# Attention and expert kernel: query products moved to the end of the half batch before, latents modulated earlier

## The edit

From batch 2 on, the query product of each half is issued one half earlier, behind the value products, so that the order of the second half is logits, weighted values, keys, values, queries, and that of the first half logits, keys, output projection, values, queries. The conversions of the queries (`q_hi`, `q_lo`) move to the start of the half that follows. `modulate` stands on DVE between the two `inverse_sums` of the first half and no longer behind the first probability transpose; `kv_hi` stands on ACT behind the second `normalise` and no longer behind the fourth. Two waits guard bank 4: a query product of the second half (H = 1) waits for the low part of the weighted values that lay there (`v_ol`), and the weighted values of H = 1 wait until the newest queries were read (`v_q`). Batches 0 and 1 keep most of their old order. The diff, with the plumbing of the `second` and `last` flags cut:

```diff
@@ scalar @@
             def half_0(b, par, first=False, second=False, last=False):
-                if first:
+                if not second:
                     q_hi(h + 1, 1)
                 exps(h, b, 0, 0)
-                if not first:
+                if second:
                     q_hi(h + 1, 1)
                 k_hi(h + 1, 1, 0)
...
                     normalise(h, 0, p)
-                    if not last and p == (1 if first else HP - 1):
+                    if not last and p == (HP - 1 if second else 1):
                         kv_hi(b + 1, 1 - par)
...
             def half_1(b, par, first=False, final=False):
                 h = 2 * b + 1
+                if not first and not final:
+                    q_hi(h + 1, 0)
                 exps(h, b, 1, 0, final)
...
                 exps(h, b, 1, 3, final)
-                if not final:
+                if first:
                     q_hi(h + 1, 0)
@@ vector @@
                 inverse_sums(h, 0)
-                if first:
+                if not second and not last:
                     modulate(b + 1, 1 - par)
                 inverse_sums(h, 1)
                 if not first and not second:
                     residual(b - 2)
                 transpose_blocks(h, 0, 0)
-                if not first and not last:
+                if second:
                     modulate(b + 1, 1 - par)
...
             def half_1(b, par, first=False, second=False, final=False, norm=True):
                 h = 2 * b + 1
-                for g in range(2):
-                    row_max(h, g)
+                row_max(h, 0)
+                if not first and not final:
+                    q_lo(h + 1, 0)
+                row_max(h, 1)
...
                 inverse_sums(h, 1)
+                if first:
+                    q_lo(h + 1, 0)
                 if not final:
-                    q_lo(h + 1, 0)
@@ tensor @@
             def q_unit(h, b, H, par):
-                if H == 0 and not early(h, 4):
-                    pe.wait_ge(v_ol, h - 2)
+                if H == 1 and not early(h, 5):
+                    pe.wait_ge(v_ol, h - 3)
...
             def times_v(h, b, H, par, final=False):
+                    if H == 1 and not (isinstance(h, int) and h + 4 > HALVES):
+                        pe.wait_ge(v_q, h + 4)
...
             def half_0(b, par, first=False, second=False, last=False):
                 logits(h, 0)
-                if not first:
+                if second:
                     q_unit(h + 1, b, 1, par)
...
                     v_unit(h, 0, par, tile)
+                if not first and not last:
+                    q_unit(h + 2, b + 1, 0, 1 - par)
...
             def half_1(b, par, first=False, final=False):
                         k_unit(h + 1, b + 1, 0, 1 - par, i)
-                    q_unit(h + 1, b + 1, 0, 1 - par)
+                    if first:
+                        q_unit(h + 1, b + 1, 0, 1 - par)
...
                     v_unit(h, 1, par, tile, final=final)
                 if final:
                     output_projection(b - 1)
+                elif not first:
+                    q_unit(h + 2, b + 1, 1, 1 - par)
```

More of the change, by code:

```diff
@@ L673, in tail_hi, with half_0 @@
                 tokens_hi(act, XT, PS[:, TOK_LAST[n], :], 2 * n, 2).then_inc(a_xth, 1)
-            def half_0(b, par, first=False, last=False):
+            def half_0(b, par, first=False, second=False, last=False):
                 h = 2 * b
-                if first:
+                if not second:
                     q_hi(h + 1, 1)
                 exps(h, b, 0, 0)
-                if not first:
+                if second:
                     q_hi(h + 1, 1)
@@ L715, in half_1, with batch @@
                         v_all(h, 1, par, tile)
-            def batch(b, par, first=False, last=False):
-                half_0(b, par, first, last)
+            def batch(b, par, first=False, second=False, last=False):
+                half_0(b, par, first, second, last)
                 half_1(b, par, first, last)
@@ L747, in _ @@
             batch(0, 0, first=True)
-            batch(1, 1)
+            batch(1, 1, second=True)
             batch(2, 0)
@@ L1139, in last_projection, with half_0 @@
                        lambda m, c: wo[m][:, HP * H + c, :], range(HP)).then_inc(t_out, 1)
-            def half_0(b, par, first=False, second=False):
+            def half_0(b, par, first=False, second=False, last=False):
                 h = 2 * b
@@ L1172, in half_1 @@
                     output_projection(b - 1)
+                elif not first:
+                    q_unit(h + 2, b + 1, 1, 1 - par)
             def batch(b, par, first=False, second=False, last=False):
-                half_0(b, par, first, second)
+                half_0(b, par, first, second, last)
                 half_1(b, par, first, last)
```

## The computation

```python
x = layer_norm(ctx, ln1_w, ln1_b)                          # 128 x 256 per batch
lat = layer_norm(layernorm(x_in), ln2_w, ln2_b)
lat = lat * (1.0 + scale[:, None, :]) + shift[:, None, :]  # "modulate"
q = einsum('bld,ed->ble', lat, Wq)
k, v = split(einsum('bld,ed->ble', concat((x, lat)), Wkv), 2)
w = softmax(einsum('bhqd,bhkd->bhqk', q * s, k * s))
out = einsum('bhqk,bhkd->bhqd', w, v)                      # then heads are joined
x = x_in + einsum('ble,de->bld', out, Wo)
# then x = x + shared_expert(layernorm(x)) + routed_experts(layernorm(x))
```

## The kernel as it stood

| | before |
|---|---|
| median of 3 runs | 681.28 us (680.77 to 681.95) |
| profiled execution: its time, its span | 684.3 us, 682.6 us |
| PE busy | 669.3 us, 98% of the span |
| PEld busy | 621.9 us, 91% |
| DVE, ACT, POOL busy | 69%, 63%, 40% |
| PE busy, DVE busy, ACT busy from 220 to 280 us | 60.0, 49.3, 49.6 of 60 us |
| the same from 0 to 40 us (start-up) | 34.5, 29.7, 27.3 of 40 us |

### One profiled run, no edit

The page is one execution under the profiler, slowest core; times in us unless marked ns, Lnnn a source line. Parts: engine busy times, 40 slices in busy tenths (PEclk is TensorE's granted clock), DMA queues, the critical chain, the costliest instruction groups (busy, mean ns, idle before and its releaser), DMA issues. The chain is left out here.

```text
span 682.6 us, 17829 instructions
## 1 busy us (share of the span) xinstructions
PE 669.3 (98%) x5891; PEld 621.9 (91%) x5892; DVE 471.7 (69%) x972; ACT 432.4 (63%) x1170; POOL 270.4 (40%) x428
## 2 busy tenths in 40 slices
PE   8889999999999999999999999999999999999997
PEld 7779999899899999998999988898899999999997
DVE  5887878877877877787788657466645786444443
ACT  3897888888878788788888874532434554222222
POOL 1753334243242342433465641047420454424333
PEclk9989999999999999999999999999999999999999
DMA  7544455555455455455446432103667999888870
GB/s 278 167 139 111 139 148 140 125 142 156 118 143 153 120 146 146 124 141 150 135 124 172 124 94 94 54 1 95 184 210 238 322 341 286 256 265 259 259 243 5
DMA packets 77934, 111.74 MB, mean 164 GB/s; under 512 B 28732, under 2 KB 45758, under 8 KB 77632
## 3 DMA queue, kind: packets, MB, share of 16 engines
q1 hardware_dynamic: 66016, 92.73, 45.5%
q0 software_dynamic: 8864, 18.38, 9.5%
q10 hardware_dynamic: 3008, 0.03, 0.3%
HBM read 63.74 MB, written 16.67 MB: 118 GB/s over the span
## 5 line engine op out<-in xcount | busy, mean ns | idle before, releaser
L1034 PE MATMUL PS<-BIG 128*128 128x256 f32 (+1 forms) x1164 | 195.9, 322 | 4.3 <-DVE BIG L825 2.1
L1034 PEld LDWEIGHTS PS<-BIG 128*128 128x128 f32 x1164 | 163.6, 189 | 21.9 <-issue 5.1
L653 ACT ACTIVATE PR<-PS,NMX 128x256 f32<-128x256 f32 x256 | 119.1, 484 | 41.3 <-DVE NMX L838 41.2
L2125 PE MATMUL PS<-XST,W 128*128 128x128 f32 x1012 | 116.7, 275 | 0.0
L496 POOL DMA_DIRECT2D PT<-PR x128 | 65.2, 515 | 127.1 <-DVE PR L850 80.6
L2125 PEld LDWEIGHTS PS<-XST,W 128*128 128x128 f32 x1012 | 115.0, 192 | 0.1
L662 ACT ACTIVATE PR<-PR,RINV 128x256 f32<-128x256 f32 x256 | 106.1, 520 | 0.0
L850 DVE STREAM_TRANSPOSE PR<-PR 128x512 f32<-128x512 f32 x124 | 81.9, 688 | 4.3 <-ACT PR L662 1.2
L838 DVE TENSOR_REDUCE NMX<-PS 128x4 f32<-128x1024 f32 x64 | 75.5, 1198 | 0.1
L1594 POOL DMA_INDIRECT out_x<-YS,WHO x23 | 31.6, 1375 | 84.9 <-DVE YS L1975 74.1
L1052 PE MATMUL PS<-KVF,WQ 128*128 128x128 f32 x512 | 63.8, 278 | 0.0
(11 more groups left out here) (191 smaller groups left out, 1101.9 us busy)
## 6 DMA issues: line engine op xcount, KB each, us to landing
PT<-PR SPq DMA_DIRECT2D x368, 64.0 KB, 2.3
W<-in_w SPq DMA_DIRECT2D x29, 640.0 KB, 4.4
W<-in_w SPq DMA_DIRECT2D x21, 768.0 KB
PT<-PR POOLq DMA_DIRECT2D x128, 64.0 KB, 2.5
turned<-CXN SPq DMA_DIRECT2D x15, 256.0 KB, 2.0
INT<-turned POOLq DMA_DIRECT2D x56, 64.0 KB, 2.8
xs_sorted<-C SPq DMA_DIRECT2D x26, 128.5 KB, 3.0
W<-in_w SPq DMA_DIRECT2D x8, 352.0 KB, 3.9
```

Source lines behind the costliest of these rows:

```text
L653: last = act.activation(probs, logits, ACT.Exp, bias=NMX[:, g, own, p % 2:p % 2 + 1], accum_out=SUM[:, p, own:own + 1])
L1034: last = pe.matmul(dst, stat(s, k), mov(m, k), start=n == 0, stop=n == len(todo) - 1)
L2125: last = pe.matmul(h[:, P * c:P * (c + 1)], lhs13(W13[par], k, c), XST[par][:, :, k, :], start=k == 0, stop=k == KD - 1)
```

## Measured

The kernel now needs 1.2% more time.

The changed kernel takes 689.0 us (median of 4 runs, 688.15 to 690.71) against 681.0 us for the kernel before (median of 4 runs); the ratio is 1.0123 with a 95% interval of 1.011 to 1.0136. That is 8.0 us slower, more than the 3.3 us that were forecast.

The account below looks back on a forecast made before the run. The prediction took TensorE to bound the attention part. From 681.3 us it took 2.8 us for narrow queries and added 5.6 us for key-split waits and 0.5 us for modulation and guard: about 684.6 us, range 677.5 to 691 us.

Parts of the forecast that it names:

- TensorE bounds the attention part, and its units already stand back to back: Steady loop: TensorE units follow each other without waiting on other engines, 24.70 us between first-half logits; removing DVE or ACT waits gains nothing.
- Narrow queries in front of the logits save 0.1 us in 28 places, 2.8 us: Before the logits, batches 1 to 14: narrow queries instead of 512-wide values save some 0.1 us, twice per batch, about 2.8 us.
- The stronger case that the prediction named: Before the logits: the 0.36 us idle vanishes in full, 28 times, 10 us against 5.6 us of new waits, giving 677 us.
- Without the queries in between, the values wait for the key split, 0.4 us a batch, 5.6 us in all: Second half: value tiles wait for the key remainders, about 0.4 us a batch with the hand-over, 5.6 us over 14 batches.
- Earlier modulation and the guard of bank 4 cost 0.5 us together: Modulation blocks DVE until turned inputs land, and second-half weighted values wait for a query remainder: 0.5 us together.
- the blocking of DVE: Earlier modulation holds DVE until the turned inputs land; counted within the 0.5 us shared with the weighted values' wait.

## Review

### Why the prediction was wrong

The direction was right, the size was not: 3.3 us slower were forecast, 8.0 us were measured (681.0 to 689.0 us). The main cause of the loss is that TensorE, with no queries between keys and values any more, waits for the split of the keys, 0.35 us in each of 14 batches; queries that wait for late latents come second. Two terms of the sum failed.

**TensorE bounds the attention part, and its units already stand back to back.** Right. Before, a batch takes 24.70 us of TensorE units with no wait on another engine, and the order with only the queries of H = 1 moved takes 24.68 us in every batch.

**Narrow queries in front of the logits save 0.1 us in 28 places, 2.8 us.** This step failed; the saving is nil. The 0.36 us of idle ahead of the logits was read as a price of the 512-wide values. It is a price of the logits that follow, whose weights are of half height (64 rows): values and queries fill 2.95 + 1.79 = 4.74 us with the values in front of the logits, and 2.65 + 2.10 = 4.75 us with the queries there, so whichever unit stands in front takes 0.30 or 0.31 us longer. With only the 14 query products of the second halves moved the kernel took 681.1 us, ratio 1.0003 (0.9994 to 1.0012). The gap had been counted where it shows; the slots of both units should have been added up. The stronger case that the prediction named, that the 0.36 us vanish in full, fails the same way: the idle went, all but 0.12 us, and the time did not. The Trainium skill, "TensorEngine Tiling (Array Packing)", section Key Properties, says that a change of the tiling mode drains TensorE. By that rule some price falls at the change whichever unit is drained, and the trace agrees: the first load of the half-height logits keeps clear of the last full-height one behind either unit, by 0.36 us of idle behind values and 0.12 us behind queries. That the height is the reason, and not something else in the logits, is argued; no run changed the height alone.

**Without the queries in between, the values wait for the key split, 0.4 us a batch, 5.6 us in all.** Right, and the main cause of the outcome. The keys' slot grew from 2.74 to 3.07 us, the two value tiles wait 0.25 and 0.16 us for DVE's key remainders, and a batch takes 0.34 to 0.35 us longer, 4.9 us over 14 batches. With GpSimd loading the inputs first, so that little else than this wait was left in the loop, most batches still took 25.03 to 25.06 us and the kernel 687.3 us; with a query product put back between keys and values these waits were gone, and an undisturbed batch took 24.68 us.

**Earlier modulation and the guard of bank 4 cost 0.5 us together.** This step failed; it is the second part of the loss. The guard costs nothing in the loop: the weighted values, which wait at it, fill 3.64 us in the kernel before (150.19 to 153.83 us) and in the changed one (153.16 to 156.80 us). But the queries at the end of the first half need the next latents, and those come of a transfer that lands only a little before they are due: in an undisturbed batch the latents are ready 0.43 us before the queries load. DVE, sent there early, waits for the transfer 22.5 us in ten of 13 batches. In most batches that stays hidden; it shows where something comes on top: a pause of 2.27 us on GpSimd in batch 9 (which the kernel before has too, for nothing), and weight splits on GpSimd beside the modulation in batch 13. This makes 2.5 us in batches 2 to 14, and another wait of 1.55 us in batch 1. The prediction had named the blocking of DVE, but worked its 0.5 us out from no row, and left out that the moved queries themselves would wait for the latents.

With no saving, 4.9 us for the keys and some 4 us for the latents, the sum comes to about 9 us, against 8.0 us measured. What does not add up lies in batch 1 and the start-up, where the profiles differ by more than that, and was not taken apart.

The two waits cannot be taken off one by one as a sum suggests, and neither is small alone. With the queries of H = 1 put back between keys and values, 4.6 us of key waits went, but the waits for latents grew from 2.5 to 5.4 us, and the time fell by 2.4 us only, to 686.6 us, still 5.7 us over the kernel before; 2.1 us of that growth is one batch in which the turned rows landed late, and that this comes of the edit is not shown. With the inputs loaded first alone it was 687.3 us, 6.4 us over, and with both 684.6 us. What brought the time back was the old place for the queries of H = 0, which both fills the gap behind the keys and needs no early latents: 682.4 us with modulation still early, 681.1 us with modulation, and the rounding behind it, at the old place. The 1.3 us between these two go by the trace to DVE, held for inputs that have not landed: in two batches a query product waited 1.12 and 0.46 us for a PSUM bank that DVE freed late, and both waits were gone.

### What to carry to other kernels

Where an engine runs without waits, a unit that stands between a producer and its consumer is also the cover of the conversion between them; before moving it, compare its slot (1.79 us here) with the time that the conversion still needs (the waits were 0.25 and 0.16 us). An idle gap in front of a unit need not belong to the unit ahead of the gap; here it belonged to the logits behind it. Add up the slots of both neighbours in either order. Work that is sent ahead of a transfer makes its engine stand and wait (here DVE, about 2 us a batch), and spends the room that hides a late one; look for the latest landing, not for the median.

### What the runs showed of the hardware

- GpSimd pauses 2.27 to 2.28 us in batch 9, between the probability moves and the input loads, in all five kernels that issue them in this order, the kernel before and the changed one among them. In the two that put the loads first, a pause of 2.10 us falls among the loads of that batch. What it is stayed open: the profile calls it issue.
- The modulation's instructions take 0.34 us, but some take 0.70 to 0.90 us in batch 13, where GpSimd splits weights. With the loads put first and the queries of H = 1 put back between keys and values, the four of that batch take 0.70, 0.42, 0.88 and 0.42 us, and each ends 0.08 us after the GpSimd instruction beside it. In the kernel before, the first of the four takes 0.88 us beside such a split, and the other three, with GpSimd idle, 0.33 to 0.34 us. The Trainium skill, "SBUF — State Buffer", section Who interferes with whom, says that VectorE and GpSimd share a pair of ports that one instruction holds until it ends, and that `tensor_scalar` can need it; the rows agree. That the ports are the reason is argued from these times; no run took GpSimd's splits away.
